# Routing lists of a two-expert layer: each column's tile compared and scaled in one VectorE operation, the rows of four passes made by ScalarE

**Profiler page.** How to read it: one execution, slowest core, us unless ns; L and a number is a source line. 1 busy time by engine, 2 the same in 40 slices (tenths; PEclk the granted TensorE clock), 3 DMA queues, 4 the chain that set the end, 5 groups by cost and what they waited for, 6 DMA issues and landing times. The chain is left out here.

```text
span 2551.1 us, 38592 instructions
## 1 busy us (share of the span) xinstructions
PE 2167.4 (85%) x11571; PEld 1663.5 (65%) x11571; DVE 1547.6 (61%) x3628; ACT 1292.7 (51%) x3507; POOL 1268.1 (50%) x1224
## 2 busy tenths in 40 slices
PE   7568878878888878878878878686999999999997
PEld 5335555555555555555555555486999999999997
DVE  6257767767676767767767767877444444444442
ACT  4456656656656656656656656565333333333332
POOL 2435555555555555555555555001555555555553
PEclk9778888888888888888888889757999999999999
DMA  7734444444444444444444444776222222222221
GB/s 221 207 105 119 133 126 127 134 127 126 135 130 123 134 126 127 134 127 126 134 129 124 134 129 116 257 234 114 36 38 38 38 36 37 38 38 38 36 37 27
DMA packets 164107, 280.47 MB, mean 110 GB/s; under 512 B 36736, under 2 KB 115361, under 8 KB 163778
## 3 DMA queue, kind: packets, MB, share of 16 engines
q0 software_dynamic: 66720, 149.75, 24.8%
q1 hardware_dynamic: 88618, 121.01, 15.0%
q10 hardware_dynamic: 8568, 7.25, 0.9%
HBM read 240.94 MB, written 36.97 MB: 109 GB/s over the span
## 5 line engine op out<-in xcount | busy, mean ns | idle before, releaser
L667 POOL DMA_INDIRECT arena<-h_tab,src x880 | 838.1, 952 | 724.0 <-PE psum L854 357.3
L833 PE MATMUL psum<-arena 128*128 128x256 f32 x1760 | 528.8, 427 | 31.2 <-issue 20.2
L1620 ACT ACTIVATE arena<-psum,arena 128x128 f32<-128x128 f32 x840 | 240.1, 368 | 518.4 <-PE psum L1570 518.4
L854 PE MATMUL psum<-arena 128*128 128x264 f32 x1760 | 482.5, 398 | 4.1 <-DVE arena L945 1.1
L833 PEld LDWEIGHTS psum<-arena 128*128 128x128 f32 x1760 | 343.7, 207 | 124.6 <-issue 73.6
L854 PEld LDWEIGHTS psum<-arena 128*128 128x128 f32 x1760 | 319.0, 191 | 132.8 <-issue 79.0
L1570 PEld LDWEIGHTS psum<-arena 128*128 128x128 f32 x3360 | 393.1, 193 | 7.5 <-issue 2.1
L1570 PE MATMUL psum<-arena 128*128 128x128 f32 x3360 | 393.7, 276 | 1.8 <-DVE arena L1642 1.8
L1586 PE MATMUL psum<-arena 128*128 x1680 | 379.8, 379 | 0.0
L925 DVE SCALAR_TENSOR_TENSOR arena<-arena,a_dst,psum 128x512 f32<-128x512 f32 x440 | 326.1, 741 | 68.5 <-remote 52.4
L1532 POOL DMA_INDIRECT out_rows<-arena,src x105 | 212.8, 2027 | 247.6 <-DVE arena L1655 244.7
(11 more groups left out here) (222 smaller groups left out, 2071.6 us busy)
## 6 DMA issues: line engine op xcount, KB each, us to landing
arena<-rel_list SPq DMA_DIRECT2D x110, 512.0 KB
arena<-in_W SPq DMA_DIRECT2D x16, 1024.0 KB, 12.8
arena<-h_tab,src POOLq DMA_INDIRECT x880
arena<-ea_slots SPq DMA_DIRECT2D x440, 27.0 KB
arena<-in_x SPq DMA_DIRECT2D x12, 896.0 KB, 7.7
h_tab<-arena SPq DMA_DIRECT2D x6, 924.0 KB, 5.9
out_rows<-arena SPq DMA_DIRECT2D x5, 896.0 KB, 5.1
xn<-arena ACTq DMA_DIRECT2D x5, 896.0 KB, 6.9
```

The source lines that it names most:

```text
L667: pool.indirect_dma_start(rows[:, s % RING, k, :], None, d.h_tab[:, :], bass.IndirectOffsetOnAxis(ap=c.src[:, s * U + k:s * U + k + 1], ax ...
L833: last = nc.tensor.matmul(ps[:, HDT + x, y * UE:(y + 1) * UE], hj[:, (s // 2 * 2 + y) % HJ, x * P:(x + 1) * P], oht[:, half % OT, (u + y) ...
L854: last = nc.tensor.matmul(ps[:, AGG + a % 2, 0:HS], oh[:, a % OH, k, :], rows[:, a % RING, k, :], start=(k == 0), stop=(k == U - 1))
L1620: last = nc.scalar.activation(hT[:, b, h * P:(h + 1) * P], ps[:, UP + 2 * b + half, h % 4 * P:(h % 4 + 1) * P], ACT.Gelu, bias=b1_now[:, b ...
```

**Starting point.**

- time, median of 3 (lowest, highest): 2545.79 us (2539.64, 2547.27)
- profiled execution: time, span: 2552.94 us, 2551.1 us
- mean granted TensorE clock: 0.893
- busy, share of the span: TensorE, VectorE, ScalarE, GpSimd: 85%, 61%, 51%, 50%
- tile compares of the list loop (L1423, VectorE): 14 of 947 ns, from 1735.8 us on
- row compares of the list loop (L1434, VectorE): 14 of 1085 ns, the last starts at 1762.84 us
- scaling of the tiles (L1337, ScalarE): 98 of 372 ns, 1736.8 to 1765.2 us
- matmul instructions of the loop (L1350, TensorE): 196, 1737.8 to 1765.9 us

**Computes.**

```python
def reference(x, src, dst, edge_attr_3, ...):
    ...
    edge_index = jnp.stack([src, dst])
    x = x + _L0_gnn_ref(_layernorm(x, axis=-1), L0_gnn_W, ...)         # 6250 nodes, 256 wide
    x = x + _L0_ffn_ref(_layernorm(x, axis=-1)[None], L0_ffn_Wr, ...)[0]
    return x

def _L0_ffn_ref(x, Wr, br, ln_g, ln_b, W1, b1, W2, b2):
    ...
    logits = xt @ Wr + br                       # 8 experts
    probs = jax.nn.softmax(logits, axis=-1)
    top_p, top_idx = jax.lax.top_k(probs, TOP_K)      # TOP_K = 2
    weights = top_p / top_p.sum(axis=-1, keepdims=True)
    ...
    h = jax.nn.gelu(jnp.einsum('end,edh->enh', xe, W1) + b1[:, None, :], approximate=False)
    y = jnp.einsum('enh,ehd->end', h, W2) + b2[:, None, :]
    y_tok = jnp.transpose(y, (1, 0, 2))
    sel = jnp.take_along_axis(y_tok, top_idx[:, :, None], axis=1)
    out = (weights[:, :, None] * sel).sum(axis=1)
    return out.reshape(B, S, D)
```

**Patch.** The tile compare of a whole pass and ScalarE's 98 scalings are replaced by 98 VectorE operations, one per column, each with two scalars from memory (the tile number to compare with, the code to multiply by). The one-hot rows of passes 2, 5, 8 and 11 are made by ScalarE in a third buffer, as relu(1 - (row - n)^2): a Square for each column and one Relu for the pass. VectorE makes the rows of the other ten passes, before their tiles. In prepare, a semaphore of its own is replaced by another count of an existing one.

```diff
--- before.py
+++ after.py
@@ -121,11 +121,11 @@
 
     with ExitStack() as ctx:
         (consts_made, zeros_made, w_loaded, small_loaded, hi_loaded, hi_made, val_in_psum, below_made, counted,
-         t_capped, j_made, t_made, t_stored, t_loaded, wa_made, wa_copied, stats, merged, var_made, sd_made, rs_made, sums_made,
+         j_made, t_made, t_stored, t_loaded, wa_made, wa_copied, stats, merged, var_made, sd_made, rs_made, sums_made,
          xT_made, xT_copied, h_made, h_copied, zeros_stored, lists_gathered, tiles_gathered, rel_made, src_made, turned,
          turned_back, derived, links_made, ends_same, cut, rests) = semaphores(
             nc, ctx, "p_consts", "p_zeros", "p_w", "p_small", "p_hi", "p_himade", "p_val", "p_below", "p_counted",
-            "p_tcap", "p_j", "p_tmade", "p_tstored", "p_tloaded", "p_wa", "p_wacopied", "p_stats", "p_merged", "p_var", "p_sd", "p_rs",
+            "p_j", "p_tmade", "p_tstored", "p_tloaded", "p_wa", "p_wacopied", "p_stats", "p_merged", "p_var", "p_sd", "p_rs",
             "p_sums", "p_xT", "p_xTcopied", "p_h", "p_hcopied", "p_zerost", "p_listgat", "p_tilegat", "p_rel", "p_srcf",
             "p_turned", "p_back", "p_derived", "p_links", "p_endsame", "p_cut", "p_rests")
         rows_stored, lists_stored, rel_stored, prev_loaded = c.rows_stored, c.lists_stored, c.rel_stored, c.prev_loaded
@@ -537,8 +537,8 @@
                 dve.wait_ge(below_made, g + 1)
                 nc.vector.tensor_reduce(t_col[:, g:g + 1], below, AX.X, ALU.add).then_inc(counted, 1)
             dve.wait_ge(counted, SG)
-            nc.vector.tensor_scalar(t_col, t_col, float(PAIRS - 1), None, ALU.min).then_inc(t_capped, 1)
-            dve.wait_ge(t_capped, 1)
+            nc.vector.tensor_scalar(t_col, t_col, float(PAIRS - 1), None, ALU.min).then_inc(counted, 1)
+            dve.wait_ge(counted, SG + 1)
             nc.vector.tensor_tensor(j_col, slot_id, t_col, ALU.subtract).then_inc(j_made, 1)
             nc.vector.tensor_copy(t_col_i.bitcast(I32), t_col).then_inc(t_made, 1)
             dve.wait_ge(j_made, 1)
@@ -1271,8 +1271,8 @@
 
 
     with ExitStack() as ctx:
-        (step, p_made, ranks, gates_made, list_step, rows_made, tiles_made, picked, listed) = semaphores(
-            nc, ctx, "r_step", "r_p", "r_ranks", "r_gates", "r_lstep", "r_rows", "r_tiles", "r_picked", "r_listed")
+        (step, p_made, ranks, gates_made, list_step, rows_made, act_rows, picked, listed, squared) = semaphores(
+            nc, ctx, "r_step", "r_p", "r_ranks", "r_gates", "r_lstep", "r_rows", "r_actrows", "r_picked", "r_listed", "r_squared")
         logits = c.arena[:, LOGITS_AT:LOGITS_AT + J * X]
         C = J * X
         at = EX_AT
@@ -1298,8 +1298,12 @@
         ROWS = GT
         COLS = TOPK * J
         at = ACC_AT
-        in_row = take(2 * ROWS * P).rearrange("p (b q n) -> p b q n", b=2, q=ROWS)
-        in_tile, in_list = (take(2 * ROWS * LIST_TILES).rearrange("p (b q n) -> p b q n", b=2, q=ROWS) for _ in range(2))
+        in_row = take(3 * ROWS * P).rearrange("p (b q n) -> p b q n", b=3, q=ROWS)
+        in_list = take(2 * ROWS * LIST_TILES).rearrange("p (b q n) -> p b q n", b=2, q=ROWS)
+        PASSES = COLS // ROWS
+        BY_ACT = list(range(2, PASSES, 3))
+        BY_DVE = [i for i in range(PASSES) if i not in BY_ACT]
+        buffer_of = {i: 2 if i in BY_ACT else BY_DVE.index(i) % 2 for i in range(PASSES)}
         assert at <= XT_AT
 
         tile_no, tile_i, row_no, value = (ap[:, 0:COLS] for ap in (same, score_, rest, total))
@@ -1328,13 +1332,15 @@
         def _(act):
             act.wait_ge(step, 12)
             nc.scalar.activation(gap, gap, ACT.Exp).then_inc(p_made, 1)
-            for i in range(COLS // ROWS):
-                act.wait_ge(tiles_made, i + 1)
-                if i >= 2:
-                    act.wait_ge(listed, (i - 1) * ROWS)
+            act.wait_ge(list_step, 8)
+            for r, i in enumerate(BY_ACT):
+                if r:
+                    act.wait_ge(listed, (BY_ACT[r - 1] + 1) * ROWS)
                 for q in range(ROWS):
                     n = i * ROWS + q
-                    nc.scalar.activation(in_list[:, i % 2, q, :], in_tile[:, i % 2, q, :], ACT.Identity, scale=value[:, n:n + 1]).then_inc(picked, 1)
+                    nc.scalar.activation(in_row[:, 2, q, :], c.iota_row[:, :], ACT.Square, bias=row_no[:, n:n + 1], scale=-1.0).then_inc(squared, 1)
+                act.wait_ge(squared, (r + 1) * ROWS)
+                nc.scalar.activation(in_row[:, 2], in_row[:, 2], ACT.Relu, bias=c.ones[:, 0:1], scale=-1.0).then_inc(act_rows, 1)
 
         @block.tensor
         def _(pe):
@@ -1343,11 +1349,14 @@
             nc.tensor.matmul(ps[:, 0, 0:C], c.tri[:, :], total, start=True, stop=True).then_inc(ranks, 1)
 
             for i in range(COLS // ROWS):
-                pe.wait_ge(rows_made, i + 1)
+                if i in BY_ACT:
+                    pe.wait_ge(act_rows, BY_ACT.index(i) + 1)
+                else:
+                    pe.wait_ge(rows_made, BY_DVE.index(i) + 1)
                 for q in range(ROWS):
                     n = i * ROWS + q
                     pe.wait_ge(picked, n + 1)
-                    nc.tensor.matmul(ps[:, 2, 0:LIST_TILES], in_row[:, i % 2, q, :], in_list[:, i % 2, q, :], start=n == 0,
+                    nc.tensor.matmul(ps[:, 2, 0:LIST_TILES], in_row[:, buffer_of[i], q, :], in_list[:, i % 2, q, :], start=n == 0,
                                      stop=n == COLS - 1).then_inc(listed, 1)
 
         @block.vector
@@ -1419,9 +1428,13 @@
             for i in range(COLS // ROWS):
                 cols = slice(i * ROWS, (i + 1) * ROWS)
                 if i >= 2:
-                    dve.wait_ge(picked, (i - 1) * ROWS)
-                nc.vector.tensor_tensor(in_tile[:, i % 2], columns.unsqueeze(1).to_broadcast([P, ROWS, LIST_TILES]),
-                                        tile_no[:, cols].unsqueeze(2).to_broadcast([P, ROWS, LIST_TILES]), ALU.is_equal).then_inc(tiles_made, 1)
+                    dve.wait_ge(listed, (i - 1) * ROWS)
+                if i in BY_DVE:
+                    nc.vector.tensor_tensor(in_row[:, buffer_of[i]], c.iota_row[:, :].unsqueeze(1).to_broadcast([P, ROWS, P]),
+                                            row_no[:, cols].unsqueeze(2).to_broadcast([P, ROWS, P]), ALU.is_equal).then_inc(rows_made, 1)
+                for q in range(ROWS):
+                    n = i * ROWS + q
+                    nc.vector.tensor_scalar(in_list[:, i % 2, q, :], columns, tile_no[:, n:n + 1], value[:, n:n + 1], ALU.is_equal, ALU.mult).then_inc(picked, 1)
                 if i == 2:
                     dve.wait_ge(p_made, 1)
                     nc.vector.tensor_scalar(gate_sum, gap, 1.0, None, ALU.add).then_inc(gates_made, 1)
@@ -1429,11 +1442,6 @@
                     nc.vector.reciprocal(gate1, gate_sum).then_inc(gates_made, 1)
                     dve.wait_ge(gates_made, 2)
                     nc.vector.tensor_tensor(gate2, gap, gate1, ALU.mult).then_inc(gates_made, 1)
-                if i >= 2:
-                    dve.wait_ge(listed, (i - 1) * ROWS)
-                nc.vector.tensor_tensor(in_row[:, i % 2], c.iota_row[:, :].unsqueeze(1).to_broadcast([P, ROWS, P]),
-                                        row_no[:, cols].unsqueeze(2).to_broadcast([P, ROWS, P]), ALU.is_equal).then_inc(rows_made, 1)
-
             u = many.rearrange("p (u e) -> p u e", e=X)
             nc.vector.tensor_tensor(u, tile_id.unsqueeze(2).to_broadcast([P, XS_TILES, X]), upto.unsqueeze(1).to_broadcast([P, XS_TILES, X]),
                                     ALU.is_ge).then_inc(step, 1)
```

**Outcome.** About level: a run takes 0.33% more time than it did.

| | before | after |
|---|---|---|
| time, median of 34 runs each | 2549.62 us | 2558.21 us |
| ratio, 95% interval | | 1.0033 [1.0026, 1.0040] |
| profiled execution's span | 2551.1 us | 2552.0 us |
| list loop in the profiled execution, first row compare or tile operation to the operation behind the last pass | 28.03 us (1735.81 to 1763.84) | 34.98 us (1729.96 to 1764.94) |
| mean granted TensorE clock | 0.893 | 0.895 |

The change makes the kernel 0.33% slower: 8.4 us of 2549.6, between 6.6 and 10.2 by the interval. The two profiled executions are only 0.9 us apart, because in the one of after the list loop began 5.85 us earlier. Of the stages ahead of it the change touches only one line of prepare, and in the profiles of all eight kernels of this document the compared stretch begins anywhere from 1725.4 to 1738.9 us.

A forecast was written before the change was run, and what follows sets the result against it. The prediction took VectorE to bound the list loop: 23.0 us added minus 17.2 removed, about 6 us longer, less some tenths for TensorE's shorter tail. It forecast 2550.5 us, between 2543 and 2559.

The forecast's parts named there:

- The bound: List loop of the routing stage: VectorE's work is the path; everything behind waits for it and the last matmul.
- The strongest way to the other side: List loop: second scalar free back to back, 0.15 us each, 14.7 us in all, kernel at 2543.5 us; no own chance.
- The other rival: List loop: two-operation form at one element per ns, 0.29 us each, kernel at 2557 us; no own chance.
- 23.0 minus 17.2: VectorE in the list loop: 98 added operations at 0.235 us minus the work removed, about 6 us longer.
- The 17.2 us: Removed from VectorE in the loop: tile compares 12.2 us, four row compares 4.0, waiting for TensorE about 1.
- the 0.18 us called fixed: Fixed share of a two-scalar operation's 0.32 us from start to start, used to price the 98 small operations.
- Less some tenths: Behind the list loop: TensorE's shorter tail may return some tenths of a us.
- the small change in the first stage: First stage, ahead of the loop: predicted to be worth nothing.
- the bound of 0.3%: Whole kernel: chance 0.67 within 0.3%, 0.30 slower by more, 0.03 faster by more.
- ScalarE's rows: List loop: seven Squares and one wide Relu, some 3.5 us a pass in over 4 us available; not the limit.

**Why it came out as predicted, and what was sized too small.**

**The bound was right.** The prediction took VectorE for the bound of the list loop and everything behind the loop for waiting on it. (It had VectorE without a gap from the third pass on; in the trace it is from its wait in the fourth on, and the sum counts that wait.) After the change VectorE is busy 34.91 of the loop's 34.98 us, and the stretch from its start to the experts' first gather grew by 6.87 us, the kernel by 8.4 us (6.6 to 10.2). From that gather to the end it is 784.0 us before and 783.9 after.

**The main cause of the slowdown** is VectorE's price for 98 small operations, each with two scalars from memory: 0.247 us each from start to start, 24.2 us in all. They replace fourteen wide tile compares (12.2 us), four row compares (4.0 us) and 1 us of waiting: 24.2 - 17.2 = 7.0 us, and the loop grew by 6.95 us. It was shown by taking a part of the cost away: with a constant in place of the second scalar from memory each operation took 0.186 us, which is 6.0 us less in 98. The loop took 29.23 us in place of 34.98, and the kernel 1.0005 times the time before, with an interval from 0.9993 to 1.0018. (Its lists hold only spare rows, but its experts stage was no shorter.) And by its parts: with the small operations kept and all rows on VectorE again, the kernel took 1.0044 times the time before and the stretch to the gather grew by 10.9 us; the rows on ScalarE thus give back 4.0 us by the traces, just what four row compares cost. Of the 24.2 us the two scalars are about 11.9, the elements 5.6 and the fixed part 6.8.

**The strongest way to the other side did not come.** It said that a second scalar costs nothing when operations follow closely, 0.15 us each, so that the kernel gets a little faster. In groups timed alone, an operation of 109 elements took 0.126 us with two constants, 0.184 with one scalar from memory and 0.247 with two: about 0.06 us for each scalar, also back to back. The other rival, that the form runs at one element per ns, each operation costs 0.29 us and the kernel ends at 2557 us, did not come either, though its time is nearer to the measured one: from 27 to 109 elements an operation grew by 0.52 ns an element, two per ns. The wide two-tensor compares go at half that rate (0.87 us for 763 elements, 1.00 for 896: 0.98 ns an element). The Trainium skill, VectorE: DVE Perf Modes, in its perf-mode tier table, has fp32 scalar operations from SBUF at twice the rate of two-tensor ones; the 0.52 and 0.98 ns here agree. The Trainium skill says on the same page, in "The TRN2 errata — SBUF-src ops pay a fixed extra latency per instruction", that one large tile pays this latency once and many small tiles pay it each time. Of the rise from 12.2 us for 14 wide compares to 24.2 us for 98 small operations, a fixed part of this kind is 0.07 us each, 6.8 us; half of an operation's 0.247 us is the price of its two scalars.

**The terms that were too small.** The sum was "23.0 minus 17.2", about 6 us. The 17.2 us held. The operation was put at 0.235 us and measured 0.247: 1.2 us short in 98. It was near partly by luck. It was worked out from a pair of two-scalar operations with PSUM input, 0.32 us from start to start for 128 elements, and the 0.18 us called fixed come out only if those elements go at one per ns, which the prediction did not say and its rows did not show; at two per ns they would have been 0.25 us. What was measured beside the elements' share is 0.19 us. "Less some tenths" for a shorter tail was nearly empty: from the operation behind the loop to the gather it is 3.24 us before and 3.16 after. That the small change in the first stage is worth nothing was not tested alone; the kernel with the constant for a scalar, at 1.0005, has it too. And the predicted time of 2550.5 us added only 4.7 us to a median of three runs that was itself low (2545.8 for 2549.6 in 34 runs). So the measured 2558.21 us is inside the range of 2543 to 2559 but near its top, and the loss, 0.33%, is just over the bound of 0.3% behind which the prediction put only 0.30 of its chance. The interval, 0.26% to 0.40%, holds that bound too.

**ScalarE's rows were sized well enough.** The prediction gave them 3.5 us in two passes' time. Measured were 2.15 us for seven Squares and 1.04 us for the Relu, 3.2 us for one pass, and neither VectorE nor TensorE waited for them. But ScalarE has this time only because the scaling left it: when it kept the 98 scalings and made the rows too, TensorE waited for it, and the kernel took 1.0067 times the time before.

**What the prediction did not see** is that the way TensorE is fed matters. With the changed kernel's work on VectorE, but TensorE waiting for all seven columns of a pass at once, the loop took 38.37 us in place of 34.98. TensorE worked in bursts, its granted clock was 0.50 instead of 1.00 for some 3 us, and VectorE waited 3.0 us for it: about half of that by the low clock, half because TensorE started each pass later. With two wide operations for a pass's seven small ones VectorE's work is about the same (1.85 us against 1.73 a pass), but TensorE is again released once for a pass, and its clock fell to 0.51 once; that loop took 39.71 us. In the changed kernel, which releases each column, the clock stayed at 1.00 from the fourth pass on. These differences are read from one profiled execution of each kernel. The timed ratios, 1.0040 and 1.0049 against 1.0033, point the same way, but their intervals overlap.

Not settled: whether the 1.5 us between the 6.9 us of the traces and the 8.4 us of the runs is anything but the spread of the runs; and why TensorE's clock fell behind some waits and not behind others.

**What to carry to other kernels.**

When one wide operation is split into several that do more each, price them from start to start, with the fixed part and each scalar read from memory counted for every piece; here seven pieces of 109 elements cost twice the wide compare of 763 (1.73 us for 0.87). That they took the scaling off ScalarE was worth only what ScalarE could then take off VectorE. Work moved to a free engine paid exactly what it took off the engine that bounds the loop (4.0 us). And look at the engine behind: being fed piece by piece or in bursts changed when it started, in these traces its clock too, and so sent a wait back.

**What the runs showed of the hardware.**

- A VectorE compare-and-multiply of 109 float32 elements in SBUF takes 0.126 us from start to start with two constants, 0.184 with one scalar from memory, 0.247 with two; a compare alone with one scalar from memory takes 0.185, so the multiply by a constant adds nothing. Each scalar from memory costs 0.06 us, also back to back.
- TensorE's granted clock fell from its 2.4 GHz level (1.00) to its 1.2 GHz level (0.51 over 3 us and 0.52 over the next 4) after waits of 1.91 and 1.07 us around a busy pass of 1.8 us. In another kernel it fell to 0.50 for some 3 us after waits of 0.94 to 1.44 us between busy stretches of 1.8 to 3.5 us. It did not always: in the first of these loops it stayed at 1.00 behind five later waits of 1.07 to 1.28 us. With waits of 0.87 us ahead of passes of 1.86 us it stayed at 1.00 in every profile. Fourteen matmul instructions take 1.78 us at the one level and about 3.1 us at the other (6.2 us for two passes).
